# A two-layer graph-attention and mixture-of-experts kernel: layer 1's weight parts prepared in other places

## The chip, the core and the metric

The kernel runs on one core of one Trainium2 chip. A core has five engines with an instruction queue each: TensorE (PE in the profile; its weight loads are PEld), VectorE (DVE), ScalarE (ACT), GpSimd (POOL) and SyncE (SP), and 16 DMA engines that move data between the device memory and the core's own. The metric is the time of one execution in microseconds (us), the median over runs.

## The reference

There are 8192 tokens of 256 numbers, that is 128 graphs of 64 nodes. Two layers of the same structure follow each other, all in f32:

```python
x = x + gnn(layernorm(x), adj, W, a)     # attention inside each graph
x = x + moe(layernorm(x), ...)           # layer 0's moe adds its input once more; layer 1's doesn't

def gnn(h, adj, W, a):
    Wh = h @ W
    e = (Wh @ a1)[:, :, None] + (Wh @ a2)[:, None, :]    # layer 1: e if e > 0 else 0.2 * e
    attention = softmax(where(adj > 0, e, -9e15))
    return elu(attention @ Wh)
```

The mixture (moe) sends each token to the two experts of eight with the largest logits and adds their weighted outputs. An expert is two matrix products with an activation between them (gelu in layer 0, relu in layer 1). Layer 0's experts are 256 by 256 and 256 by 256; layer 1's are 256 by 512 and 512 by 256.

## The kernel before

**Tiles and stages.** The tokens are 64 tiles of 128, in 8 groups of 8 tiles. Each layer has an attention stage, a stage of logits and tables (which token goes to which expert), and an experts' stage. The order of every engine's work is written out by hand, one program for each engine; the engines meet only at semaphores (`wait_ge` and `then_inc`), and each engine takes its instructions in order. So an instruction that waits holds everything behind it on its engine.

**Layer 1's attention.** The experts' outputs of layer 0 lie in the device memory. GpSimd fetches the two rows of each token with indirect DMAs, one for each tile and choice (`gather_outputs`, L606), so 16 a group. The ring they land in holds two groups; from group 2 on GpSimd waits, ahead of every second tile, until TensorE has turned the tiles that lay there before. VectorE adds the rows, weighted, to the tokens (`add_outputs`, L1330), four tiles at a time. ScalarE takes their squares (`squares`, L1058), and VectorE makes the reciprocal roots (`first_rstd`, ending in L1367). TensorE turns the tiles two at a time (`turn_x`, L779), ScalarE copies them (`copy_xT`, L1031), TensorE multiplies with W (`project`, L792), and ScalarE scales the rows (`scale_rows`, L1042). Then the scores are made (`diagonal` on ScalarE, L1050 and L1051; `edges` on TensorE; `leak` on ScalarE, L1065), VectorE makes the softmax, TensorE turns the probabilities in 32 small transposes (`turn_probs`, L814), ScalarE copies them (`copy_probs`, L1078), TensorE applies them (`attend`, L824), and ScalarE and VectorE make elu and add it (`exp_of_rows`, L1086). The loop over groups g runs all of this for group g from the scores on, and the first part for group g+1, interleaved. SyncE stores each finished group (`store_x`, L461).

**Layer 1's weights.** Each weight is used as a sum of two f16 parts. For experts 0 to 3 there are eight parts j = 0 to 7 (two matrices for each expert). SyncE loads part j into one of two f32 buffers of `stage_w` (`load_weights`, L455); ScalarE makes the scaled upper part and scales the buffer (`high_part`, two activations, L1092 and L1093); then the lower part is subtracted (`low_part`, L620 on GpSimd), and the buffer is free for part j+2, for which SyncE waits. In the kernel before, ScalarE makes one upper part in each group g = 0 to 7, GpSimd one lower part behind the gathers of each group from 3 on, and three more at the end. Parts of experts 4 to 7 are prepared later, in another way, which the change leaves alone except for the place of their first two loads. GpSimd also writes two tables of row numbers (`one_hot_rows`, two iotas, L614), which a later stage needs; they stand behind the gathers of group 1. After the last lower part GpSimd makes the lower f16 parts of the tokens for the logits (L654), which TensorE turns (L854).

The layer's experts' stage runs on the same engines afterwards (VectorE's L1748 there makes f16 lower parts of gathered tokens).

Of the kernel before, what the change touches and what calls it, by code (L numbers as in the profile page):

```python
# [11 lines left out]
ALU = mybir.AluOpType  # L12
ACT = mybir.ActivationFunctionType
# [48 lines left out]
def at(n):  # L62

    return n + AHEAD


def build(nc, x_in, adj, W_gnn, a_gnn, router, gate_b, gate_bias, w1, b1, w2, b2, out):

    ctx = ExitStack()
    with ctx:  # L70
# [326 lines left out]
        def _(sp):  # L397
# [45 lines left out]
            for L in range(2):  # L443
# [20 lines left out]
                for g in range(GROUPS):  # L464
                    if L == 0:
                        if g + 2 < GROUPS:
                            load_adj(g + 2)
                        for k in range(2):
                            load_weights(g, k)
                    else:  # L470
                        load_weights(g // 2, g % 2)
                        if g:
                            store_x(g - 1)
                if L == 1:
                    for k in range(2):
                        load_weights(E // 2, k)
                    store_x(GROUPS - 1)
                sp.wait_ge(E_mm[L], at(GROUPS))
                sp.dma_start(b2_bc[:], b2[L].rearrange("(one e) d -> one (e d)", one=1).to_broadcast([P, E * D])).then_inc(b2_in, 16)

# [14 lines left out]
                        fetch_weights(E // 2 + j // 2, j % 2)  # L495

                if L == 0:
                    for s in range(SLOTS[0]):
                        u = s % SU
                        sp.wait_ge(o_ev[L], at(s + 1))  # L500
                        sp.dma_start(yslots[s * SLOT:(s + 1) * SLOT, :].rearrange("(a p) d -> p a d", p=P),
                                     o_sb[:, u * ST * D:(u + 1) * ST * D].rearrange("p (a d) -> p a d", a=ST)).then_inc(stored[u], 16)
# [11 lines left out]
        def _(pool):  # L514
# [59 lines left out]
            for L in range(2):  # L574
# [39 lines left out]
                        nc.gpsimd.iota(t_.rearrange("p (l t) -> p l t", t=2), pattern=[[1, n], [0, 2]], base=0, channel_multiplier=0,  # L614
                                       allow_small_or_imprecise_dtypes=True).then_inc(tables_ready[L], 1)

                def low_part(e, k):
                    stage, hi, lo = weight_parts(L, e, k)
                    pool.wait_ge(high_ready[L], at(e * 2 + k + 1))
                    nc.gpsimd.tensor_tensor(lo, stage, hi, ALU.subtract).then_inc(split_done[L], 1)  # L620

                if L == 0:
                    inverse_root(0)
                    no_edges(0)
                    inverse_root(1)
                    diagonal(0)
                    no_edges(1)
                    later_constants()
                    for g in range(1, GROUPS):
                        diagonal(g)  # L630
                        if g + 1 < GROUPS:
                            inverse_root(g + 1)
                        if g + 1 < GROUPS:
                            no_edges(g + 1)
                        cut_weights(g - 1, 0)
                        cut_weights(g - 1, 1)
                else:
                    for u in range(SU):
                        pool.wait_ge(stored[u], 16 + 16 * (SLOTS[0] // SU))
                    for g in range(GROUPS):  # L640
                        gather_outputs(g)
                        if g == 1:
                            one_hot_rows()
                        if g >= 3:
                            low_part((g - 3) // 2, (g - 3) % 2)
                    for g in range(GROUPS - 3, GROUPS):
                        low_part(g // 2, g % 2)

                y16_4 = y16.rearrange("p (t c) -> p t c", c=2 * D)
                y32_4 = y32.rearrange("p (t d) -> p t d", d=D)  # L650
# [372 lines left out]
        def _(act):  # L1023
# [61 lines left out]
                act.wait_ge(x_done[L], at(4 * g + q - 2))  # L1085
                A(elu_e[(4 * g + q) % 3], bank[6 + q % 2][:], ACT.Exp, bias=plus_one[:]).then_inc(elu_exp[L], 1)  # L1086

            def high_part(L, e, k):

                stage, hi, _ = weight_parts(L, e, k)  # L1090
                act.wait_ge(weights_loaded[k][L], e * 16 + 16)
                A(hi, stage, ACT.Copy, scale=WSCALE)  # L1092
                A(stage, stage, ACT.Copy, scale=WSCALE).then_inc(high_ready[L], 1)  # L1093

            for L in range(2):
                F = HID[L]
                FC = F // P
                if L == 1:
                    squares(0, 0)
                copy_xT(L, 0, 0)  # L1100
                copy_xT(L, 0, 1)
                if L == 1:
                    for j in range(4):
                        scale_rows(L, 0, j)
                    squares(0, 1)
                copy_xT(L, 0, 2)
                copy_xT(L, 0, 3)
# [1 line left out]
                    scale_rows(L, 0, j)  # L1109
                if L == 1:  # L1110
                    diagonal(L, 0)
                    squares(1, 0)
                    leak(0)
                    squares(1, 1)
# [10 lines left out]
                for g in range(GROUPS):  # L1125
# [7 lines left out]
                    if n == GROUPS:  # L1133
                        act.wait_ge(rs2_ready[L], at(1))
                        for q in range(2):
                            normalise(0, q)
                    if L == 1:
                        high_part(L, g // 2, g % 2)
                    if n < GROUPS:
                        if L == 1:  # L1140
                            scale_rows(L, n, 0)
# [109 lines left out]
        def _(dve):  # L1251
# [95 lines left out]
            def first_norm(L, g):  # L1347
# [12 lines left out]
                ch.wait()  # L1360
                ts(r.bitcast(I32), v.bitcast(I32), -0.5, float(ROOT_GUESS), ALU.mult, ALU.add).then_inc(var_ready[0], 1)

            def first_rstd(first, n):

                v, r_, u = (one(c, first, n) for c in ("var", "rstd", "ta"))
# [59 lines left out]
            for L in range(2):  # L1425
# [2 lines left out]

                if L == 1:
                    ch.mark(V.memset(probsT, 0.0))  # L1430
                for g in range(2):
                    for h in range(2):
                        if L == 1:
                            add_outputs(g, h)
                            if g == 0:
                                first_rstd(4 * h, 4)
                        else:
                            first_stats(L, g, h)
                    if L == 0:
                        first_norm(L, g)  # L1440
# [384 lines left out]
```

## Time and profile before

| | |
|---|---|
| median of 3 runs | 1404.93 us (1393.57, 1404.93, 1405.46) |
| the profiled execution | 1409.42 us; span 1407.5 us |
| TensorE busy | 1094.6 us, 78% of the span |
| VectorE | 955.4 us, 68% |
| ScalarE | 548.4 us, 39% |
| GpSimd | 698.0 us, 50% |
| mean granted TensorE clock | 0.87 of full speed |

Busy shares are averages over the stages. What limits a stage is read from the timeline of the engines in it: a row gives the start in the span, the busy time, the engine and line, the operation, what it writes and reads, how many of the same kind followed each other, and in brackets the idle time just before it with what ended that time. "issue" is time in which the engine waited for nothing that the profile shows; "remote" marks a wait whose end the profile doesn't put down to any instruction of the core.

### The profile page before, as it was taken

Reading aid. Unit: us, or ns where it says so; the run is one execution under the profiler, and the core shown is the slowest. Engines: PE = TensorE matmul, PEld = TensorE weight load, DVE = VectorE, ACT = ScalarE, POOL = GpSimd, SP = SyncE. Lnnn points to the kernel's source line nnn. Section 1 sums busy time; section 2 is a strip of 40 time slices with the busy share of each in tenths; the row PEclk is TensorE's granted clock in tenths of the full one; section 3 lists DMA queues with packets and bytes.
Section 4 is the critical chain, followed back from the end, with each engine's and each line's share of the span. In section 5 each row is a group of like instructions: output and inputs, shape, how many; then the busy total and the mean of one; then the engine's idle time right before and its main releaser. Section 6 shows DMA issues by size and latency. Waiting matters only on the chain.

```text
span 1407.5 us, 31668 instructions
## 1 busy us (share of the span) xinstructions
PE 1094.6 (78%) x9392; PEld 897.7 (64%) x9409; DVE 955.4 (68%) x1888; ACT 548.4 (39%) x1231; POOL 698.0 (50%) x754
## 2 busy tenths in 40 slices
PE   6999572589999962657677586489999998799995
PEld 5777461468888852445556472377889886587784
DVE  5788888847777742557888888756666654466664
ACT  3666575422222211556767574022222221122221
POOL 4577474155555527546761370142543115767662
PEclk9999755589999985788888758599999998899998
DMA  9211241045555543224443653565766534444430
GB/s 284 55 45 40 89 165 45 15 123 154 163 161 153 164 132 101 69 81 133 131 135 83 170 185 94 47 168 159 201 191 179 139 99 136 118 124 124 124 111 12
DMA packets 126095, 172.53 MB, mean 123 GB/s; under 512 B 35109, under 2 KB 94000, under 8 KB 125744
## 3 DMA queue, kind: packets, MB, share of 16 engines
q0 software_dynamic: 28288, 83.03, 21.9%
q1 hardware_dynamic: 89504, 88.22, 20.5%
q10 hardware_dynamic: 8208, 0.07, 1.0%
q8 instruction: 53, 0.87, 0.3%
q14 instruction: 42, 0.34, 0.1%
HBM read 100.87 MB, written 71.44 MB: 122 GB/s over the span
## 4 chain that ended last, share of the span: by engine, by line
PE 54%; issue 20%; DVE 9%; ACT 5%; POOL 5%; another core or an unknown queue 4%; DMA 2%; DVEq 1%; POOLq 0%; ACTq 0%; SPq 0%
PE bank L985 20%; PE bank L999 19%; PE bank L792 6%; PE bank L968 4%; POOL WREG L654 2%; ACT b_bc L1058 2%; PE bank L824 2%; DVE arena L1676 1%; PE bank L814 1%; ACT b_bc L1050 1%; DVE arena L1677 1%; DVE stats L1320 1%; DVE arena L1681 1%; PE bank L779 1%
## 5 line engine op out<-in xcount | busy, mean ns | idle before, releaser
L1229 ACT ACTIVATE arena<-bank,b1T 128x256 f32<-128x256 f32 (+1 forms) x464 | 176.0, 457 | 563.9 <-PE bank L985 360.9
L985 PE MATMUL bank<-arena,WREG 128*128 128x256 f16 (+1 forms) x2784 | 323.6, 268 | 23.9 <-issue 21.1
L999 PE MATMUL bank<-WREG,arena 128*128 x2544 | 310.2, 276 | 32.6 <-issue 26.2
L999 PEld LDWEIGHTS bank<-WREG,arena 128*128 128x128 f16 x2544 | 247.8, 99 | 77.2 <-issue 44.6
L985 PEld LDWEIGHTS bank<-arena,WREG 128*128 x2784 | 252.2, 99 | 65.3 <-issue 35.8
L1746 DVE CAST arena<-arena 128x1024 f16<-128x1024 f32 (+1 forms) x140 | 84.2, 602 | 186.6 <-ACT arena L1229 135.1
L678 POOL DMA_INDIRECT arena<-split_tokens,gather_row x136 | 130.1, 957 | 139.9 <-PE bank L968 60.1
L792 PE MATMUL bank<-wg_sb,arena 128*128 128x258 f32 x512 | 144.4, 430 | 47.8 <-ACT arena L1031 33.1
L606 POOL DMA_INDIRECT WREG<-expert_outputs,pos_both x128 | 126.5, 988 | 102.7 <-PE bank L779 42.2
L689 POOL DMA_INDIRECT X<-token_rows,gather_row x72 | 74.3, 1032 | 174.0 <-DMA first_rows<-X 81.1
L792 PEld LDWEIGHTS bank<-wg_sb,arena 128*128 128x128 f32 x512 | 104.4, 213 | 73.6 <-ACT arena L1031 37.8
L1748 DVE TENSOR_TENSOR arena<-arena 128x1024 f16<-128x1024 f32 (+1 forms) x140 | 135.4, 967 | 4.8
L1758 DVE SCALAR_TENSOR_TENSOR arena<-bank,b_bc 128x512 f32<-128x512 f32 (+1 forms) x152 | 97.1, 645 | 55.5 <-PE bank L999 31.3
L689 POOL DMA_INDIRECT X<-first_rows,gather_row x72 | 76.2, 1059 | 91.0 <-DMA first_rows<-X 50.0
L1740 DVE COPY arena<-bank 128x1024 f16<-128x1024 f16 x140 | 95.5, 683 | 25.8 <-PE bank L968 11.5
L706 POOL DMA_INDIRECT out<-X,scatter_row x72 | 79.8, 1109 | 51.0 <-DVE X L1771 31.7
L1042 ACT ACTIVATE arena<-bank,minus_one,cols 128x258 f32<-128x258 f32 x128 | 71.1, 565 | 74.0 <-remote 27.0
L654 POOL TENSOR_TENSOR WREG<-WREG 128x512 f16<-128x512 f32 x64 | 75.3, 1187 | 45.8 <-DVE WREG L1456 45.8
L824 PE MATMUL bank<-arena 128*128 128x256 f32 x256 | 72.5, 417 | 16.4 <-ACT arena L1078 11.2
L854 PE MATMUL bank<-ident,WREG 128*128 128x128 f16 x512 | 63.4, 301 | 18.1 <-POOL WREG L654 16.8
L1330 DVE SCALAR_TENSOR_TENSOR X<-WREG,cols,X 128x256 f32<-128x256 f32 x128 | 65.5, 570 | 17.3 <-DMA WREG<-expert_outputs,pos_both 13.6
L1410 DVE SCALAR_TENSOR_TENSOR X<-bank,X 128x512 f32<-128x512 f32 x64 | 43.8, 684 | 43.8 <-ACT arena L1086 42.5
(211 smaller groups left out, 1526.2 us busy)
## 6 DMA issues: line engine op xcount, KB each, us to landing
first_rows<-X SPq DMA_DIRECT2D x72, 257.0 KB, 4.7
expert_outputs<-arena SPq DMA_DIRECT2D x68, 256.0 KB
X<-in_x SPq DMA_DIRECT2D x16, 512.0 KB, 6.0
split_tokens<-WREG SPq DMA_DIRECT2D x16, 512.0 KB, 2.9
stage_w<-in_L_ffn_W SPq DMA_DIRECT2D x16, 512.0 KB
token_rows<-X SPq DMA_DIRECT2D x8, 1024.0 KB
token_rows<-WREG SPq DMA_DIRECT2D x16, 512.0 KB, 3.7
stage_w<-in_L_ffn_w SPq DMA_DIRECT2D x16, 256.0 KB, 2.8
```

The lines of the kernel that those rows point to most:

```text
L606: nc.gpsimd.indirect_dma_start(out=ring0[:, o:o + D], out_offset=None, in_=yslots, in_offset=bass.IndirectOffsetOnAxis(ap=pos_i[k][:, t:t ...
L654: nc.gpsimd.tensor_tensor(y16_4[:, 2 * q:2 * q + 2, D:2 * D], y32_4[:, 2 * (q % 4):2 * (q % 4) + 2, :], y16_4[:, 2 * q:2 * q + 2, 0:D], AL ...
L678: nc.gpsimd.indirect_dma_start(out=gat[:, u * 512:(u + 1) * 512], out_offset=None, in_=table, in_offset=bass.IndirectOffsetOnAxis(ap=gathe ...
L689: nc.gpsimd.indirect_dma_start(out=token_row(ST * j + a, 0, ROW), out_offset=None, in_=first_rows if f else token_rows, in_offset=bass.Ind ...
L792: last = mm(Wh_bank(t), xT[:, b:b + P], wg(L, c, 0, WA), start=c == 0, stop=c == KC - 1)
L824: last = mm(bank[6 + q % 2][:, a * D:(a + 1) * D], probsT[:, j * P:(j + 1) * P], Wh[g % 2][:, j * WA:j * WA + D], start=True, stop=True)
L985: last = mm(hb, w1_at(L, ea, wh, kc, fc), tT[:, tb:tb + width], start=n == 0, stop=n == 3 * KC - 1)
L999: last = mm(ob[a], hsrc[:, h0:h0 + P], w2_at(L, e[a % len(e)], wh, fc), start=fc == 0 and n == 0, stop=fc == FC - 1 and n == 2)
L1229: ins = A(hid[:, h0:h0 + width], bank[2 + 2 * (u % 2) + fc // 2][:, b0:b0 + width], ACT.Gelu if L == 0 else ACT.Relu, bias=cut(b1T, ea * F ...
L1740: V.tensor_copy(tT[:, (u % 2) * 4 * SLOT:(u % 2 + 1) * 4 * SLOT], bank[u % 2][:].bitcast(F16)).then_inc(T_ev[L], 1)
L1748: tt(hid_lo[:, hb:hb + FC * SLOT], hid[:, hb:hb + FC * SLOT], hid_hi[:, hb:hb + FC * SLOT], ALU.subtract).then_inc(h_split[L], 1)
L1758: ins = stt(o_sb[:, o0:o0 + width].rearrange("p (a d) -> p a d", d=D), bank[6 + u % 2][:, a * width:(a + 1) * width].rearrange("p (a d) -> ...
```

## The change

Layer 1's weight parts 0 to 7 are loaded and split in the same buffers with the same arithmetic, in other places of the programs:

- SyncE loads parts 0 and 1 in layer 0, after its last weight has been split; parts 2 to 5 stand ahead of the first store of layer 1's attention, parts 6 and 7 and the next two loads behind the stores of groups 1, 3, 5 and 6.
- ScalarE makes upper parts 0 and 1 after layer 0's last products, part 2 ahead of the second squares, part 3 behind the first diagonal, and parts 4 to 7 in groups 1, 3, 5 and 6.
- VectorE makes lower parts 0 to 3 ahead of and between its first four additions; GpSimd makes parts 4, 5 and 6 behind the gathers of groups 3, 5 and 7, and part 7 after that.
- GpSimd writes the row numbers after the last lower part.

```diff
@@ SyncE: loads and stores @@
-                        load_weights(g // 2, g % 2)
-                        if g:
-                            store_x(g - 1)
-                if L == 1:
-                    for k in range(2):
-                        load_weights(E // 2, k)
-                    store_x(GROUPS - 1)
+                        if g == 0:
+                            for j in range(2, 6):
+                                load_weights(j // 2, j % 2)
+                        store_x(g)
+                        j = {1: 6, 3: 7, 5: E, 6: E + 1}.get(g)
+                        if j:
+                            load_weights(j // 2, j % 2)
...
                 if L == 0:
+                    sp.wait_ge(split_done[0], at(2 * E))
+                    for k in range(2):
+                        n, src = ((HID[1] // P, w2[1].rearrange("e (k p) n -> p (e k) n", p=P)) if k else
+                                  (KC, w1[1].rearrange("e (k p) f -> p (e k) f", p=P)))
+                        sp.dma_start(stage_w[:, 2 * HID[1] * k:2 * HID[1] * (k + 1)].rearrange("p (k f) -> p k f", k=n),
+                                     cut3(src, 0, n)).then_inc(weights_loaded[k][1], 16)
                     for s in range(SLOTS[0]):
@@ GpSimd @@
-                def low_part(e, k):
-                    stage, hi, lo = weight_parts(L, e, k)
-                    pool.wait_ge(high_ready[L], at(e * 2 + k + 1))
-                    nc.gpsimd.tensor_tensor(lo, stage, hi, ALU.subtract).then_inc(split_done[L], 1)
+                def low_part(j):
+
+                    stage, hi, lo = weight_parts(1, j // 2, j % 2)
+                    pool.wait_ge(high_ready[1], at(j + 1))
+                    nc.gpsimd.tensor_tensor(lo, stage, hi, ALU.subtract).then_inc(split_done[1], 1)
...
                     for g in range(GROUPS):
                         gather_outputs(g)
-                        if g == 1:
-                            one_hot_rows()
-                        if g >= 3:
-                            low_part((g - 3) // 2, (g - 3) % 2)
-                    for g in range(GROUPS - 3, GROUPS):
-                        low_part(g // 2, g % 2)
+                        if g in (3, 5, 7):
+                            low_part((g + 5) // 2)
+                    low_part(E - 1)
+                    one_hot_rows()
@@ ScalarE @@
                 if L == 1:
+                    act.wait_ge(o_mm[0], at(SLOTS[0]))
+                    high_part(0)
+                    high_part(1)
                     squares(0, 0)
...
                         scale_rows(L, 0, j)
+                    high_part(2)
                     squares(0, 1)
...
                     diagonal(L, 0)
+                    high_part(3)
                     squares(1, 0)
...
-                    if L == 1:
-                        high_part(L, g // 2, g % 2)
+                    if L == 1 and g in (1, 3, 5, 6):
+                        high_part({1: 4, 3: 5, 5: 6, 6: 7}[g])
@@ VectorE @@
+            def low_part(j):
+
+                stage, hi, lo = weight_parts(1, j // 2, j % 2)
+                dve.wait_ge(high_ready[1], at(j + 1))
+                tt(lo, stage, hi, ALU.subtract).then_inc(split_done[1], 1)
...
                     ch.mark(V.memset(probsT, 0.0))
+                    low_part(0)
+                    low_part(1)
                 for g in range(2):
                     for h in range(2):
                         if L == 1:
                             add_outputs(g, h)
                             if g == 0:
                                 first_rstd(4 * h, 4)
+                            if g + h == 1:
+                                low_part(2 + g)
```

GpSimd's queue, from the first gather (L606 before, L612 after) to the end of the attention stage; L620 before and L627 after are lower parts, and the two IOTA rows are the row numbers. Before:

```order
L614 IOTA arena 128x256
L614 IOTA arena 128x288
L606 DMA WREG<-expert_outputs,pos_both 128x256 x32
L620 TENSOR_TENSOR WREG<-stage_w,WREG 128x1024
L606 DMA WREG<-expert_outputs,pos_both 128x256 x16
L620 TENSOR_TENSOR WREG<-stage_w,WREG 128x1024
L606 DMA WREG<-expert_outputs,pos_both 128x256 x16
L620 TENSOR_TENSOR WREG<-stage_w,WREG 128x1024
L606 DMA WREG<-expert_outputs,pos_both 128x256 x16
L620 TENSOR_TENSOR WREG<-stage_w,WREG 128x1024
L606 DMA WREG<-expert_outputs,pos_both 128x256 x16
L620 TENSOR_TENSOR WREG<-stage_w,WREG 128x1024 x4
```

After:

```order
L612 DMA WREG<-expert_outputs,pos_both 128x256 x64
L627 TENSOR_TENSOR WREG<-stage_w,WREG 128x1024
L612 DMA WREG<-expert_outputs,pos_both 128x256 x32
L627 TENSOR_TENSOR WREG<-stage_w,WREG 128x1024
L612 DMA WREG<-expert_outputs,pos_both 128x256 x32
L627 TENSOR_TENSOR WREG<-stage_w,WREG 128x1024 x2
L620 IOTA arena 128x256
L620 IOTA arena 128x288
```

The row numbers have moved from behind the gathers of group 1 (with 32 gathers ahead of them and 32 behind) to the end, and instead of a lower part behind each group from 3 on there is one behind groups 3 and 5 and two behind group 7: the first 64 gathers stand without anything between them, and so do the gathers of groups 4 and 5, and of 6 and 7.

ScalarE's queue, at the turn from layer 0's experts to layer 1's first group; L1058 (after: L1063) are the squares, L1031 (L1036) the copies of turned tiles, L1042 (L1047) the scaled rows, and L1097 and L1098 after are an upper part. Before:

```order
L1058 ACTIVATE b_bc,cols<-X,cols 128x256 x4
L1031 ACTIVATE arena<-bank 128x512 x2
L1042 ACTIVATE arena<-bank,minus_one,cols 128x258 x4
L1058 ACTIVATE b_bc,cols<-X,cols 128x256 x4
L1031 ACTIVATE arena<-bank 128x512 x2
L1042 ACTIVATE arena<-bank,minus_one,cols 128x258 x4
```

After:

```order
L1097 ACTIVATE WREG<-stage_w 128x1024
L1098 ACTIVATE stage_w<-stage_w 128x1024
L1097 ACTIVATE WREG<-stage_w 128x1024
L1098 ACTIVATE stage_w<-stage_w 128x1024
L1063 ACTIVATE b_bc,cols<-X,cols 128x256 x4
L1036 ACTIVATE arena<-bank 128x512 x2
L1047 ACTIVATE arena<-bank,minus_one,cols 128x258 x4
L1097 ACTIVATE WREG<-stage_w 128x1024
L1098 ACTIVATE stage_w<-stage_w 128x1024
L1063 ACTIVATE b_bc,cols<-X,cols 128x256 x4
```

Two upper parts now stand ahead of the first squares and one between the first scaled rows and the second squares.

VectorE's queue, at the first two groups' additions (L1330 before, L1340 after; L1338 and L1348 prepare the mean); L1377 after is a lower part. Before:

```order
L1330 SCALAR_TENSOR_TENSOR X<-WREG,cols,X 128x256 x4
L1330 SCALAR_TENSOR_TENSOR X,cols<-WREG,cols,X 128x256 x4
L1338 TENSOR_SCALAR cols<-cols 128x4
L1330 SCALAR_TENSOR_TENSOR X<-WREG,cols,X 128x256 x4
L1330 SCALAR_TENSOR_TENSOR X,cols<-WREG,cols,X 128x256 x4
```

After:

```order
L1377 TENSOR_TENSOR WREG<-stage_w,WREG 128x1024
L1340 SCALAR_TENSOR_TENSOR X<-WREG,cols,X 128x256 x4
L1340 SCALAR_TENSOR_TENSOR X,cols<-WREG,cols,X 128x256 x4
L1348 TENSOR_SCALAR cols<-cols 128x4
L1377 TENSOR_TENSOR WREG<-stage_w,WREG 128x1024
L1340 SCALAR_TENSOR_TENSOR X<-WREG,cols,X 128x256 x4
L1340 SCALAR_TENSOR_TENSOR X,cols<-WREG,cols,X 128x256 x4
```

The lower parts 2 and 3 stand ahead of the additions of group 1's first and second half; parts 0 and 1 stand earlier, ahead of group 0's additions.

## Rows read from the trace of the kernel before

**Rows 1.** The first line of the page: span and instructions.
```profile
span 1407.5 us, 31668 instructions
```

**Rows 2.** Busy time by stretch: PE, PEld, DVE, ACT, POOL, PEclk, DMA share, GB/s.
```profile
230.00:270.00 40.00, 14.97 (x114) 12.16 (x114) 38.64 (x57) 31.85 (x65) 0.00 (x0) 0.50 0.00 1
```

**Rows 3.** Timeline of GpSimd: start, us, instruction, count, idle before and releaser.
```profile
560.53 3.17 POOL L614 IOTA arena<- 128x256 bf16 x2
...
583.19 0.94 POOL L606 DMA_INDIRECT WREG<-expert_outputs,pos_both  x1 [7.48 <-PE bank L779]
...
602.47 0.95 POOL L606 DMA_INDIRECT WREG<-expert_outputs,pos_both  x1 [0.30 <-issue]
...
650.21 0.94 POOL L606 DMA_INDIRECT WREG<-expert_outputs,pos_both  x1 [8.22 <-PE bank L779]
...
660.74 2.14 POOL L620 TENSOR_TENSOR WREG<-stage_w,WREG 128x1024 f16<-128x1024 f32 x1
...
699.72 0.94 POOL L606 DMA_INDIRECT WREG<-expert_outputs,pos_both  x1 [1.76 <-PE bank L779]
...
709.72 2.14 POOL L620 TENSOR_TENSOR WREG<-stage_w,WREG 128x1024 f16<-128x1024 f32 x1
...
738.56 4.22 POOL L620 TENSOR_TENSOR WREG<-stage_w,WREG 128x1024 f16<-128x1024 f32 x2
...
785.27 2.27 POOL L654 TENSOR_TENSOR WREG<-WREG 128x512 f16<-128x512 f32 x2
```

**Rows 4.** Timeline of ScalarE.
```profile
551.39 0.56 ACT L1042 ACTIVATE arena<-bank,minus_one,cols 128x258 f32<-128x258 f32 x1 [9.92 <-remote]
561.91 0.57 ACT L1042 ACTIVATE arena<-bank,minus_one,cols 128x258 f32<-128x258 f32 x1 [9.95 <-remote]
565.45 0.56 ACT L1042 ACTIVATE arena<-bank,minus_one,cols 128x258 f32<-128x258 f32 x1 [2.98 <-remote]
...
588.41 1.04 ACT L1093 ACTIVATE stage_w<-stage_w 128x1024 f32<-128x1024 f32 x1
...
606.17 1.19 ACT L1078 ACTIVATE arena<-bank 64x512 f32<-64x512 f32 x2 [11.39 <-remote]
...
662.01 1.19 ACT L1078 ACTIVATE arena<-bank 64x512 f32<-64x512 f32 x2 [2.52 <-remote]
...
673.74 0.60 ACT L1065 ACTIVATE arena<-bank 128x512 f32<-128x512 f32 x1 [1.38 <-remote]
...
711.17 0.56 ACT L1042 ACTIVATE arena<-bank,minus_one,cols 128x258 f32<-128x258 f32 x1 [0.90 <-remote]
...
723.47 0.69 ACT L1086 ACTIVATE arena<-bank,plus_one 128x512 f32<-128x512 f32 x1 [1.52 <-remote]
...
739.77 0.60 ACT L1031 ACTIVATE arena<-bank 128x512 f32<-128x512 f32 x1 [0.87 <-remote]
```

**Rows 5.** Timeline of TensorE.
```profile
594.08 1.15 PE L814 MATMUL bank<-ident,arena 64*64 64x64 f32 x32
...
656.16 1.98 PE L792 MATMUL bank<-wg_sb,arena 128*128 128x258 f32 x8 [0.99 <-ACT arena L1042]
...
658.51 1.15 PE L814 MATMUL bank<-ident,arena 64*64 64x64 f32 x32
...
708.30 0.60 PE L779 MATMUL bank<-ident,X 128*128 128x128 f32 x4
...
736.35 0.60 PE L779 MATMUL bank<-ident,X 128*128 128x128 f32 x4
```

**Rows 6.** Timeline of VectorE.
```profile
568.01 0.17 DVE L1367 TENSOR_SCALAR cols<-cols 128x4 f32<-128x4 f32 x1 [12.24 <-ACT b_bc L1058]
...
637.33 2.18 DVE L1330 SCALAR_TENSOR_TENSOR X<-WREG,cols,X 128x256 f32<-128x256 f32 x5
...
738.51 6.27 DVE L1330 SCALAR_TENSOR_TENSOR X<-WREG,cols,X 128x256 f32<-128x256 f32 x5
```

**Rows 7.** VectorE by line and form, 900 to 1407: count, busy, mean ns, idle.
```profile
L1748 DVE TENSOR_TENSOR arena<-arena 128x1024 f16<-128x1024 f32 x72 | 88.2, 1225 | 2.5
```

More of the change, by code:

```diff
@@ L1086, in exp_of_rows, with high_part @@
                 A(elu_e[(4 * g + q) % 3], bank[6 + q % 2][:], ACT.Exp, bias=plus_one[:]).then_inc(elu_exp[L], 1)
-            def high_part(L, e, k):
-                stage, hi, _ = weight_parts(L, e, k)
-                act.wait_ge(weights_loaded[k][L], e * 16 + 16)
+            def high_part(j):
+                stage, hi, _ = weight_parts(1, j // 2, j % 2)
+                act.wait_ge(weights_loaded[j % 2][1], j // 2 * 16 + 16)
                 A(hi, stage, ACT.Copy, scale=WSCALE)
-                A(stage, stage, ACT.Copy, scale=WSCALE).then_inc(high_ready[L], 1)
+                A(stage, stage, ACT.Copy, scale=WSCALE).then_inc(high_ready[1], 1)
             for L in range(2):
```

## The prediction, made before the kernel was run

> **What bounds it.** The profiled execution has a span of 1407.5 us [rows 1]; with what lies around the span it is 1409.4 us, 4.5 above the median of the three runs shown (1404.9). Terms below are differences, so I add their sum to either.
>
> The change works in one stage, layer 1's attention, from the first gather of the experts' rows to the first logits. I read it in the order of who waits: the timeline of GpSimd, then of ScalarE, then of TensorE and VectorE. GpSimd's rows are runs of gathers, one every 1.26 us: 16 of them without a break from 583.19 to 602.47 + 0.95 = 603.4 [rows 3]. Such a run begins when TensorE has turned a group's first tiles and ends before the second half of the next group, so it covers the second half of one group g and the first half of the next. Behind groups 3 to 7 a lower weight part (L620, 2.1 us) stands between the halves, as at 660.74 and 709.72.
>
> ScalarE's rows show why that matters. Its idle time ends with "remote", the mark of a signal without a releaser in time. Each of these is a signal that TensorE should have given earlier. TensorE ended its 32 small transposes (L814) at 594.08 + 1.15 = 595.2 [rows 5], and ScalarE, which waits for nothing but these, went on at 606.17, 11 us later and 2.75 after the last gather of that run of 16 [rows 4]. In the next but one run the same transposes ended at 659.66; ScalarE went on at 662.01, 1.3 us after GpSimd turned from gathers to the lower part at 660.74. Likewise 711.17 (1.45 after 709.72), 739.77 (1.2 after 738.56) and 561.91 (1.4 after the run of 32 ended at 560.53). My reading: while GpSimd issues gathers without a break, signals of TensorE that come some 9 us into the run are held, and they pass 1.2 to 1.5 us after it pauses. The lower part between two halves is such a pause. In this stage the end is set by a chain of signals between TensorE, ScalarE and VectorE; GpSimd is not late with any gather, it waits for TensorE's turns.
>
> **The change, part by part.** *Loads.* Parts 0 and 1 (1 MB) move from behind layer 0's last store to the time of layer 0's tables, where the transfers' share is 0.00 for 40 us [rows 2]: nothing. Later loads stand between row stores on SyncE; each waits for a lower part that is done a group earlier, so no store is held: nothing.
>
> *Before the first gathers land.* ScalarE's upper parts 0 and 1 and VectorE's lower parts 0 and 1 lie in the time in which both wait for gathers: nothing.
>
> *First squares.* Upper part 2 (two activations of 1.04 [rows 4], about 2.0) stands ahead of the second squares. VectorE sat idle for 12.24 us until those squares ended at 568.01 [rows 6], so the 2.0 is on the path: +2.0 for TensorE's next turns and with them for the run of 16 gathers.
>
> *Row numbers.* The two iotas leave the place behind the first 32 gathers (560.53, 3.17 us). Two held signals came at 561.91 and 565.45, the second 1.75 after the iotas. If iotas hold signals as gathers do, their removal gives up to 3.5; if not, 0. The rows don't say which; I take the middle, -1.8. Together with the 2.0 that is **+0.2** (bounds -1.5 to +2.0).
>
> *Upper part 3, lower parts 2 and 3.* Lower parts cost VectorE 1.23 each (a subtraction of the same form takes 1225 ns on VectorE in the experts' stage [rows 7]), and the second waits for upper part 3. All of it comes before the transposes of 594.08, as does the upper part that leaves group 0 (-2.0). What it delays is held until 606.17 anyway: nothing, with a cover of 11 us; without that cover, +2.5 (2 x 1.23, and 2.0 - 2.0).
>
> *Run of groups 4 and 5.* The lower part at 660.74 is gone, so the run from 650.21 becomes one of 16: it lasts 20.2 us as the one from 583.19 did, and ends at 670.4. The transposes' signal then comes at about 671.8 instead of 662.01: +9.8. Against it: the second half's own wait of 1.38 before 673.74 [rows 4] no longer stands (-1.4), and group 2 loses its upper part, for which TensorE idled 0.99 before 656.16 [rows 5] (-1.0). That is **+7** (bounds: -2.4 with no hold, +9.8 with nothing given back). I stay nearer the upper bound, since the only unbroken run of 16 in this stage shows it whole.
>
> *Run of groups 6 and 7.* Likewise from 699.72, unbroken behind 709.72. Here a brake is likely: the 13th gather waits for a signal of TensorE's turns at 708.30 to 708.90, 8.6 to 9.2 us into the run, and in the run that ended at 738.56 the like turns (736.35 + 0.60) were not heard of until 739.77. If that signal is held too, GpSimd itself stops after 12 gathers, at 714.8, and the hold ends at 716.2 instead of 711.17: +5.0; unbroken it would be 721.4, +10.2. The second half's wait of 1.52 before 723.47 [rows 4] goes. Taken: **+4.5** (bounds -1.5 and +8.7).
>
> *Last lower parts.* Two stood behind the last gathers (4.22 us from 738.56). VectorE's additions beside them took 6.27 us [rows 6], the same five records without a lower part 2.18: 2.05 for each. One of the two moves away, and so do those of the two runs above. VectorE then waits for ScalarE again, so I count **-0.5** (bounds -6.1 and 0). Part 7 is now subtracted in group 6, the iotas follow it, and the logits' work on GpSimd can begin some 3 us earlier; but TensorE's first transposes for it (L854) stand behind TensorE's own attention, so that gives nothing.
>
> The Trainium skill, "SBUF — State Buffer", section "Who interferes with whom", says that VectorE with two inputs and a GpSimd instruction that reads share one pair of ports and lock each other out. The 2.05 above agrees. The same section says that only this pair contends, and transfers never hold a compute engine; by that rule the runs' lengths would cost nothing and the sum would be the third or the first rival's, not mine. The eleven microseconds before 606.17 speak against it.
>
> **Sum.** 0.2 + 7 + 4.5 - 0.5 = +11.2. On the profile 1409.4 + 11 = 1420.6; on the median 1404.9 + 11 = **1416 us**. The case's own range is 1408 to 1422.
>
> **Rivals.** *First, not slower: the break is no pause.* The holds would depend on how many signals TensorE sends, not on whether GpSimd stops. The runs then add nothing: 0.2 - 2.4 - 0.5 - 0.5 = -3.2 (of the second run I count a third of its -1.5), so **1402**. For it: the signals of 551.39 and earlier passed inside a run of 32, one of them after 9.92 us [rows 4], so a run doesn't hold for ever. Against it: five releases 1.2 to 1.5 us into a break. It decides as soon as the two runs together add less than 1 us to the waits.
>
> *Second, slower by more: both runs hold to their end.* 0.2 + 9.8 + 8.7 - 0.5 = +18.2, so **1423**. For it: the run from 583.19. Against it: the 13th gather's own wait.
>
> *Third, faster: the lock of VectorE is what counts.* If VectorE's additions set the path in groups 4 to 6, three lower parts less beside them give 3 x 2.05 = 6.1 on top of the first rival: -3.2 - 6.1 + 0.5 = -8.8, so **1396**. For it: the 6.27. Against it: behind the additions VectorE mostly waits for ScalarE.
>
> **How the numbers follow.** The forecast gets 0.50, the first rival 0.23, the second 0.15, the third 0.12. A difference under about 1% can't be told from none here, so the bounds are 1390.9 and 1419.0. Over 1419 lie three quarters of the second rival (0.11) and a quarter of the forecast (0.12): slower 0.23. Below 1390.9 lies a fifth of the third and little of the first, and one of the three runs of before was itself 0.8% lower: faster 0.05. The rest is 0.72. The range goes from the third rival's middle to just above the second's, 1396 to 1424, and leaves out about half of each.
>
> **What would show it.** Right: GpSimd's rows show 16 gathers without a break in the runs of groups 4 and 5 and of 6 and 7; ScalarE has one wait of 8 to 11 us marked remote in the first and of 4 to 10 in the second, each ending 1.2 to 2.8 us after the last gather or a stop; the first lower part of the logits (L654 before, L659 now) starts some 11 us later than 785. Term by term: the squares behind upper part 2 end 0 to 2 us later than 568.0, no wait stands on SyncE's stores, and VectorE's five records behind the last gathers take 4.2 instead of 6.27. Wrong: waits of at most 3 us in both runs, as now; or a stage that ends earlier than 785; or a move of more than 3 us outside the stage.

## The result and the profile after

The changed kernel takes 1420.74 us (median of 10 runs, 1415.38 to 1428.28); the kernel before took 1405.15 in the 10 runs beside it. The ratio is 1.0127, 95% interval 1.0087 to 1.0166: **slower by 1.3%, 15.6 us**. The profiled execution has a span of 1421.1 us, 13.6 more than before.

GpSimd's timeline, for the first and last gathers of the two runs that lost their break (and the 13th of the second), and its first lower part of the logits:

```profile
648.34 1.22 POOL L612 DMA_INDIRECT WREG<-expert_outputs,pos_both  x1 [4.53 <-PE bank L784]
...
667.98 0.94 POOL L612 DMA_INDIRECT WREG<-expert_outputs,pos_both  x1 [0.30 <-issue]
...
713.03 1.07 POOL L612 DMA_INDIRECT WREG<-expert_outputs,pos_both  x1 [4.59 <-PE bank L784]
...
728.54 0.95 POOL L612 DMA_INDIRECT WREG<-expert_outputs,pos_both  x1 [0.30 <-issue]
...
732.29 0.95 POOL L612 DMA_INDIRECT WREG<-expert_outputs,pos_both  x1 [0.30 <-issue]
...
801.27 2.38 POOL L659 TENSOR_TENSOR WREG<-WREG 128x512 f16<-128x512 f32 x2 [16.30 <-DVE WREG L1476]
```

Both runs have 16 gathers without a break, 20.6 and 20.2 us long. Before, a lower part stood behind the eighth at 660.74 and 709.72 [rows 3]. ScalarE's timeline, with three held signals and one (566.39) of the start:

```profile
566.39 0.57 ACT L1047 ACTIVATE arena<-bank,minus_one,cols 128x258 f32<-128x258 f32 x1 [3.66 <-remote]
...
671.45 1.19 ACT L1083 ACTIVATE arena<-bank 64x512 f32<-64x512 f32 x2 [13.63 <-remote]
...
724.49 0.57 ACT L1047 ACTIVATE arena<-bank,minus_one,cols 128x258 f32<-128x258 f32 x1 [2.33 <-remote]
...
736.01 1.19 ACT L1083 ACTIVATE arena<-bank 64x512 f32<-64x512 f32 x2 [8.08 <-remote]
```

Where ScalarE copies the turned probabilities (L1083) it waited 2.52 us at 662.01 [rows 4]; now 13.63, until 2.5 us behind the last gather, and 8.08 in the second run, until 2.8 behind it. TensorE's timeline for the same transposes (L819):

```profile
657.09 1.15 PE L819 MATMUL bank<-ident,arena 64*64 64x64 f32 x32
...
721.66 0.92 PE L819 MATMUL bank<-ident,arena 64*64 64x64 f32 x24
...
724.50 0.27 PE L819 MATMUL bank<-ident,arena 64*64 64x64 f32 x2 [0.49 <-issue]
...
728.03 0.26 PE L819 MATMUL bank<-ident,arena 64*64 64x64 f32 x1 [1.16 <-issue]
```

In the first run all 32 had ended at 658.2, 13.2 us before ScalarE went on. In the second TensorE itself slowed: the last eight came one or two at a time with gaps of 0.4 to 1.2 us, and the signal of the last (728.3) was heard at 736.0. VectorE's timeline, for the end of the first reciprocal roots' wait and the five additions behind the last gathers:

```profile
570.84 0.17 DVE L1383 TENSOR_SCALAR cols<-cols 128x4 f32<-128x4 f32 x1 [19.71 <-ACT b_bc L1063]
...
760.77 4.21 DVE L1340 SCALAR_TENSOR_TENSOR X<-WREG,cols,X 128x256 f32<-128x256 f32 x5
```

These answer to [rows 6]: the squares are done 2.8 us later (the first gather was 1.3 later), and the five additions take 4.21 for 6.27. The first lower part of the logits starts at 801.27 for 785.27 before, 16.0 us later.

### The profile page after: what moved, and what is told of

Its sections match the earlier page's. It is cut to its first block, busy times and chain, and to the rows that moved or that the text cites. A ratio compares the mean times of both kernels' runs of the same rounds, so it can differ in the third digit from the quotient of the medians.

```text
span 1421.1 us, 31669 instructions
## 1 busy us (share of the span) xinstructions
PE 1101.4 (78%) x9392; PEld 903.7 (64%) x9409; DVE 955.9 (67%) x1892; ACT 549.8 (39%) x1231; POOL 686.9 (48%) x750
## 4 chain that ended last, share of the span: by engine, by line
PE 53%; issue 20%; DVE 8%; POOL 6%; another core or an unknown queue 4%; ACT 4%; DMA 3%; SPq 1%; DVEq 1%; POOLq 0%; ACTq 0%
PE bank L990 19%; PE bank L1004 18%; PE bank L797 6%; PE bank L973 4%; PE bank L829 2%; POOL WREG L659 2%; DVE arena L1696 1%; POOL WREG L612 1%; PE bank L926 1%; POOL X L694 1%; ACT b_bc L1063 1%; DMA stage_w<-in_L_ffn_W 1%; PE bank L819 1%; DVE arena L1697 1%
## 5 line engine op out<-in xcount | busy, mean ns | idle before, releaser
L1004 PE MATMUL bank<-WREG,arena 128*128 x2544 | 307.1, 275 | 31.5 <-issue 25.0
L797 PE MATMUL bank<-wg_sb,arena 128*128 128x258 f32 x512 | 152.6, 447 | 53.7 <-ACT arena L1036 42.2
L612 POOL DMA_INDIRECT WREG<-expert_outputs,pos_both x128 | 126.2, 986 | 131.4 <-PE bank L784 66.5
L797 PEld LDWEIGHTS bank<-wg_sb,arena 128*128 128x128 f32 x512 | 109.3, 222 | 82.0 <-ACT arena L1036 45.8
L1047 ACT ACTIVATE arena<-bank,minus_one,cols 128x258 f32<-128x258 f32 x128 | 71.6, 565 | 76.5 <-PE bank L797 28.3
L829 PE MATMUL bank<-arena 128*128 128x256 f32 x256 | 75.8, 434 | 24.8 <-ACT arena L1083 19.9
L829 PEld LDWEIGHTS bank<-arena 128*128 128x128 f32 x256 | 54.9, 219 | 40.4 <-ACT arena L1083 21.5
L859 PE MATMUL bank<-ident,WREG 128*128 128x128 f16 x512 | 63.5, 301 | 17.7 <-POOL WREG L659 16.6
```

Source lines behind the costliest of these rows:

```text
L612: nc.gpsimd.indirect_dma_start(out=ring0[:, o:o + D], out_offset=None, in_=yslots, in_offset=bass.IndirectOffsetOnAxis(ap=pos_i[k][:, t:t ...
L797: last = mm(Wh_bank(t), xT[:, b:b + P], wg(L, c, 0, WA), start=c == 0, stop=c == KC - 1)
L829: last = mm(bank[6 + q % 2][:, a * D:(a + 1) * D], probsT[:, j * P:(j + 1) * P], Wh[g % 2][:, j * WA:j * WA + D], start=True, stop=True)
L1004: last = mm(ob[a], hsrc[:, h0:h0 + P], w2_at(L, e[a % len(e)], wh, fc), start=fc == 0 and n == 0, stop=fc == FC - 1 and n == 2)
```

## The experiments

The table reads the same three lengths from ScalarE's and GpSimd's timelines of every kernel: the stage from the first gather to the end of the last exponent of rows (`exp_of_rows`), and from the end of group 1's and group 3's exponents to the copies of group 2's and group 4's probabilities (these lie in the two runs in question). The ratio is to the kernel before on the same chip; it took 1398.7 us beside the first four of the new kernels, 1388.7 and 1384.6 beside the next two fours, so that times expected against 1405 are to be read as differences. The stage of one and the same kernel differed by 10.4 us (before) and 6.9 us (changed) between two traces, so a smaller difference of two stages says little; the two lengths repeat within 2 us. The diffs show the main lines only; the waits and counts that go with them are left out.

| kernel | ratio, 95% interval | stage, us | to group 2's copy | to group 4's copy |
|---|---|---|---|---|
| before | | 272.7 | 11.8 | 12.0 |
| changed | 1.0127 (1.0087 to 1.0166) | 290.6 | 23.1 | 23.1 |
| row numbers as breaks | 1.0043 (1.0004 to 1.0082) | 274.0 | 11.8 | 12.9 |
| before, lower parts in pairs | 1.0178 (1.0100 to 1.0257) | 293.8 | 23.0 | 23.1 |
| breaks of 0.17 us | 1.0137 (1.0042 to 1.0233) | 282.4 | 19.6 | 23.0 |
| breaks of 0.36 us, first gathers too | 1.0120 (1.0042 to 1.0198) | 291.8 | 23.3 | 23.0 |
| breaks of 0.82 and 1.15 us | 1.0106 (1.0055 to 1.0157) | 284.7 | 22.5 | 22.5 |
| half rows | one run | 279.0 | 19.6 | 22.5 |
| breaks at tiles 26, 40, 56 | 0.9961 (0.9933 to 0.9990) | 253.6 | 11.9 | 11.4 |
| the same, again | 0.9982 (0.9953 to 1.0011) | 256.4 | 11.7 | 11.8 |
| also at tiles 10 and 14 | 0.9959 (0.9927 to 0.9992) | 266.5 | 11.9 | 18.0 |
| before, again | one run | 262.3 | 11.6 | 12.7 |
| changed, again | 1.0133 (1.0093 to 1.0172) | 283.7 | 21.2 | 22.9 |
| before, break at tile 26 | 0.9991 (0.9965 to 1.0018) | 266.8 | 11.9 | 11.7 |

**The break put back, by other work.** The changed kernel with its own iotas in the place of the two lost breaks; every lower and upper part stays where the change put it:

```diff
                         if g in (3, 5, 7):
                             low_part((g + 5) // 2)
+                        if g in (4, 6):
+                            one_hot_rows((g // 2 - 2,))      # one of the two iotas
                     low_part(E - 1)
-                    one_hot_rows()
```

> The changed kernel, with its two iotas of row numbers taken from the end and put behind the gathers of groups 4 and 6, one each; the lower parts stay where the change put them. Theory (a break in GpSimd's gathers releases TensorE's held signals): both runs of 16 become 8 + 8, ScalarE's waits of 13.6 and 8.1 us ahead of its copies of the probabilities go back to 1 to 3 us, and about 9.8 + 10.2 = 20 us go: 1401 us (1396 to 1407). Rival (the lower parts that moved to other engines, the squares or the loads are what costs): the iotas change nothing there, 1421 us (1417 to 1425).

GpSimd's and ScalarE's timelines:

```profile
657.90 1.53 POOL L620 IOTA arena<- 128x256 bf16 x1
...
708.56 1.72 POOL L620 IOTA arena<- 128x288 bf16 x1
```

```profile
659.23 1.19 ACT L1084 ACTIVATE arena<-bank 64x512 f32<-64x512 f32 x2 [2.40 <-remote]
```

The wait of 13.6 is 2.40, and ends 1.33 us behind the start of the iota. Both lengths fall back (23.1 to 11.8, 23.1 to 12.9), and the stage loses 16.6 us. The time went from 1.27% above the kernel before to 0.43%, and the two intervals just miss each other (1.0082 and 1.0087). So most of the loss is the missing break, and iotas, which read nothing, do as well as lower parts: the rival of the expectation falls.

**The break taken away, without the rest of the change.**

```diff
 (the kernel before)
-                        if g >= 3:
-                            low_part((g - 3) // 2, (g - 3) % 2)
-                    for g in range(GROUPS - 3, GROUPS):
-                        low_part(g // 2, g % 2)
+                        if g in (3, 5, 7):
+                            low_part((g - 3) // 2, 0)
+                            low_part((g - 3) // 2, 1)
+                    for k in range(2):
+                        low_part(3, k)
```

> The kernel before, with one edit: GpSimd makes its lower parts in pairs behind the gathers of groups 3, 5 and 7 and at the end, so nothing stands behind groups 4 and 6; all else as before. Theory: each of the two runs of 16 costs about 10 us, so 1405 + 20 = 1425 us (1418 to 1430), with one wait of ScalarE of 8 us or more in each run that ends 1.2 to 2.8 us behind its last gather. Rival (the break is no pause; the change's other edits cost the time): 1405 us (1402 to 1408).

```profile
606.32 1.19 ACT L1079 ACTIVATE arena<-bank 64x512 f32<-64x512 f32 x2 [11.55 <-remote]
...
670.13 1.19 ACT L1079 ACTIVATE arena<-bank 64x512 f32<-64x512 f32 x2 [13.07 <-remote]
...
734.47 1.19 ACT L1079 ACTIVATE arena<-bank 64x512 f32<-64x512 f32 x2 [7.43 <-remote]
```

ScalarE's timeline has three holds now: the one behind group 2 that the kernel before always had, and two new ones. The stage is 21.1 us longer than the first trace of before, the time 1.8% above it. This one edit costs as much as the whole change, within the two intervals.

**Shorter breaks.** Three kernels give the same places a shorter instruction of GpSimd (an iota of fewer numbers, written over later; the second kernel has them ahead of tiles 4, 8 and 12 as well):

```diff
+                def short_break(n):
+                    nc.gpsimd.iota(lanes[:, 0:n], ...).then_inc(tables_ready[1], 1)
...
                     for t in range(g * GT, (g + 1) * GT):
+                        if t in (40, 56):
+                            short_break(n)
```

> The changed kernel, with a very short instruction of GpSimd (an iota of 16 numbers for each partition, written over later) behind the gathers of groups 4 and 6. If any break releases the signals, however short: as with the iotas of full size, 1401 us. If the release needs the 1.2 to 1.5 us that passed behind the last gather in the kernel before: the waits stay at 13 and 8 us and the time at 1421 us. In between, about 1410 us, if a short break lets through a part of what is held.

> The changed kernel, with five breaks (an iota of 256 numbers for each partition, some 1.6 us, written over at the end): ahead of tiles 4, 8 and 12, which cuts the first 32 gathers into four runs of 8, and ahead of tiles 40 and 56 as in the run with row numbers as breaks. Theory: the first waits of ScalarE in this stage (9.1 and 9.9 us, ended near 551.7 and 562.2 while the first 32 gathers were issued) are held signals too; released at a break they lose some 5 us each, against 3 x 1.6 us of later gathers: about 5 us less than the run with the row numbers as breaks, 1396 us. Rival (the first gathers themselves are late, and ScalarE waits for their rows): the breaks add 5 us, 1406 us.

> The changed kernel with a break of about 0.75 us behind the gathers of group 4 and one of about 1.1 us behind those of group 6 (iotas of 62 and 92 lanes, written anew at the end). A break of 0.36 us released nothing, one of 1.5 us all. If a break must outlast the 1.2 to 1.5 us that a release takes, both runs keep their waits of 13 and 8 us: 1421 us. If 1.1 us are enough, only the first run keeps it: 1411 us. If 0.75 us are enough: 1402 us.

GpSimd's and ScalarE's timelines of the third of them, with the last transposes of each run from TensorE's between:

```profile
650.52 0.82 POOL L611 IOTA arena<- 128x124 bf16 x1
...
712.28 1.15 POOL L611 IOTA arena<- 128x184 bf16 x1
```

```profile
656.41 0.28 PE L832 MATMUL bank<-ident,arena 64*64 64x64 f32 x2 [1.13 <-issue]
...
715.76 0.28 PE L832 MATMUL bank<-ident,arena 64*64 64x64 f32 x2 [0.40 <-issue]
```

```profile
663.70 1.19 ACT L1096 ACTIVATE arena<-bank 64x512 f32<-64x512 f32 x2 [6.67 <-remote]
...
725.16 1.19 ACT L1096 ACTIVATE arena<-bank 64x512 f32<-64x512 f32 x2 [8.78 <-remote]
```

The iota of the second kernel took 0.36 us, not 1.6, so it says nothing on the first gathers. With 0.17, 0.36, 0.82 and 1.15 us the lengths stay at 19.6 to 23.3 us, where 1.53 and 1.72 us (above) brought them to 11.8 and 12.9. This does not give the length that a break needs, which the expectations asked for: at all six places the break was over 2.5 to 7.5 us before TensorE ended its transposes. In the third kernel the breaks ended at 651.3 and 713.4, the transposes at 656.7 and 716.0. The signal that mattered had not been sent, and the break could not release it. A short break behind the end of the transposes was not run.

In the first of these kernels GpSimd stopped by itself behind 12 gathers in both runs, for a signal of TensorE's turns:

```profile
659.96 0.94 POOL L624 DMA_INDIRECT WREG<-expert_outputs,pos_both  x1 [2.37 <-remote]
```

Even so the two lengths are 19.6 and 23.0 us: there TensorE's transposes themselves took 7.1 and 9.5 us, for 1.15 in a piece.

**Bytes or descriptors.** A descriptor is a written order to the DMA engines for one transfer. The changed kernel with gathers of 128 numbers for 256, into a ring that GpSimd clears first; half of layer 0's expert outputs is left out:

```diff
-                                out=ring0[:, o:o + D], out_offset=None, in_=yslots,
+                                out=ring0[:, o:o + D // 2], out_offset=None, in_=yslots.rearrange("r (h d) -> (r h) d", h=2),
```

> The changed kernel, but each gather of layer 1's attention fetches 128 numbers of a row instead of 256 (512 bytes for 1024; as many descriptors), into a ring that GpSimd clears first; half of the experts' outputs of layer 0 is left out, so only this stage's rows are to be read, some 8 us later in the span. If the making of descriptors by GpSimd holds the signals, gathers still start every 1.25 us and the two runs of 16 hold ScalarE 8 to 14 us, as in the changed kernel. If the bytes in flight hold them, the waits shrink to half or less.

```profile
705.27 1.14 POOL L612 DMA_INDIRECT WREG<-expert_outputs,pos_both  x1 [1.66 <-PE bank L786]
```

```profile
728.16 1.19 ACT L1085 ACTIVATE arena<-bank 64x512 f32<-64x512 f32 x2 [11.92 <-remote]
```

A gather still takes 0.95 us and the next starts 1.25 later; the second run, unbroken, holds ScalarE 11.92 us (its transposes had ended at 716.7, 11.5 us earlier), and the first stops by itself behind 12. The bytes are not it. Nor is it the DMA engines' time as a whole: between 510 and 790 us the gathers' queue moved 8.40 MB for 16.79, in 32 packets a gather for 48, and its packets took 11.6% of the 16 engines' time for 21.7%. That leaves GpSimd's writing of the descriptors, which no run isolates. The Trainium skill, "Perfetto Trace Analysis", section "DMA Instruction — SWDGE (GPSIMD)", says that such a row ends when the descriptors are written, not when the data has moved; that the rows stayed as long with half the bytes agrees.

**Where more could be had.** Breaks of 1.5 us in the changed kernel, at tiles 40 and 56 as above and in the run behind group 2, then in the first gathers too:

```diff
                     for t in range(g * GT, (g + 1) * GT):
+                        if t in (26, 40, 56):
+                            short_break(128)
```

The second kernel has `(10, 14, 26, 40, 56)`; the iota writes each of the 128 numbers twice.

> The changed kernel with breaks of 1.5 us (an iota of the row numbers of 128 lanes, written anew at the end) ahead of tiles 26, 40 and 56: the two that the row numbers gave, and one more in the run behind group 2, after 12 of its 16 gathers. In the run with the row numbers as breaks TensorE ended its 32 transposes at 598.9 us there, and ScalarE went on at 605.9, behind the last gather. Theory: the break at about 599.0 lets the signal through at 600.3, 5.6 us earlier: 1396 us (1391 to 1401), 0.4% below the run with the row numbers. Rival (what follows waits for the gathers, which are now 1.7 us later): 1402 to 1404 us.

> As the run with the break ahead of tile 26, with two more breaks in the first 32 gathers, ahead of tiles 10 and 14 (after 20 and 28 gathers, at about 546 and 557 us). TensorE's first four signals of that stretch were sent by 541 to 546 us and seen at 551, 562 and 566. Theory: they are seen by 547.5 and 559, and the stage starts 5 us earlier at least: 1390 us (1385 to 1396). Rival (the first 32 gathers, now 3.4 us later, are what the second group waits for): 1400 us.

GpSimd's and ScalarE's timelines of the first:

```profile
599.26 1.53 POOL L611 IOTA arena<- 128x256 bf16 x1
```

```profile
600.27 1.19 ACT L1096 ACTIVATE arena<-bank 64x512 f32<-64x512 f32 x2 [1.74 <-remote]
```

The first does what was expected: ScalarE goes on at 600.27, 1.0 us into the break, for 605.9 in the kernel with the row numbers as breaks, and its stage is the shortest of all. Its gain over the kernel before (0.4%, in the repetition 0.2%) is at the edge of what can be told. The breaks in the first gathers missed by their sum, though not at the start. The third of ScalarE's first waits ended 39.9 us behind the first gather, for 44.4 without these breaks:

```profile
559.55 0.56 ACT L1060 ACTIVATE arena<-bank,minus_one,cols 128x258 f32<-128x258 f32 x1 [4.36 <-remote]
```

By the first diagonal the gain was gone (57.0 us behind the first gather for 56.5); between them lie new waits of ScalarE marked remote, beside the next gathers, the first of 2.96 us at 567.41. Then TensorE took 6.1 us for group 0's transposes instead of 1.3, and their copy came 83.5 us behind the first gather, for 79.0. That kernel also shows a break that came too early for a signal: the transposes ended at 702.8, 1.2 us behind the break. Its timelines of GpSimd and ScalarE:

```profile
700.03 1.53 POOL L611 IOTA arena<- 128x256 bf16 x1
```

```profile
708.97 1.19 ACT L1096 ACTIVATE arena<-bank 64x512 f32<-64x512 f32 x2 [5.88 <-remote]
```

**The two kernels again, and the kernel before with a break,** all on one chip:

```diff
 (the kernel before)
+                        if t == 26:
+                            nc.gpsimd.iota(lanes.rearrange("p (l t) -> p l t", t=2), pattern=[[1, P], [0, 2]], ...)
```

> The kernel before, unchanged, for a trace from the chip of the next three runs. It tells how far a stage's length moves from one execution to the next: from the first gather to the end of the last exponent of rows it was 272.7 us in the first trace. If the holds follow from the order of the instructions, it is 270 to 276 us again, with one hold of 11 us behind group 2.

> The changed kernel, unchanged. If the holds behind groups 4 and 6 follow from the order of the instructions, the same stage takes 287 to 293 us (290.5 in its first trace), 13 to 23 more than the kernel before on this chip, and the time is 1.1 to 1.5% above it. If the first trace had a bad draw, the stage is 280 us or less and the time within 0.7%.

> The kernel before with one edit: a break of 1.5 us (the 128 row numbers written once more) ahead of tile 26, after 12 of the 16 gathers that had no break; all else as before. Theory: the hold of 11 us that ended at 606.2 ends near 600.5, and the stage is 5 to 6 us shorter: 0.4% faster than before (0.994 to 0.998). Rival (what made the run with a break at tile 26 faster was the change's other edits): no difference, 0.999 to 1.002.

> The changed kernel with breaks ahead of tiles 26, 40 and 56, once more, beside the kernel before with its one break on the same chip. If the breaks alone make its gain over the kernel before, it ends within 0.2% of that one. If the change's other edits (loads earlier, four lower parts by VectorE, fewer lower parts beside VectorE's additions) are worth something once the breaks are there, it is 0.3 to 0.8% below it.

The changed kernel has its two holds again, its stage is 21.3 us longer than that of the kernel before, and its ratio repeats (1.0133). The stage of the kernel before came out at 262.3 us, 8 below the lowest that was expected: its hold behind group 2 repeats (11.20 us for 11.39), other waits do not. The kernel before with a break missed. GpSimd's, TensorE's and ScalarE's timelines:

```profile
597.81 1.52 POOL L604 IOTA arena<- 128x256 bf16 x1
```

```profile
598.53 0.27 PE L818 MATMUL bank<-ident,arena 64*64 64x64 f32 x2 [1.19 <-issue]
```

```profile
605.79 1.19 ACT L1082 ACTIVATE arena<-bank 64x512 f32<-64x512 f32 x2 [6.64 <-remote]
```

The last transpose ended at 598.8, one microsecond into the break, and its signal was held for the last four gathers after all. In the kernel of the same place that worked, the transposes had ended at 593.6 and the break began at 594.7 (the repetition). But a signal sent late in a break is not always held. The third break of that repetition, in the timelines of GpSimd, TensorE and ScalarE:

```profile
697.68 1.52 POOL L611 IOTA arena<- 128x256 bf16 x1
```

```profile
698.76 0.24 PE L832 MATMUL bank<-ident,arena 64*64 64x64 f32 x1 [0.54 <-issue]
```

```profile
699.24 1.18 ACT L1096 ACTIVATE arena<-bank 64x512 f32<-64x512 f32 x2
```

This signal was sent at 699.0, 1.3 us into the break, and ScalarE went on 0.24 us later. Over all kernels, in the runs of groups 2 and 3, 4 and 5, and 6 and 7, 14 breaks of 1.5 us or more ended at least 0.1 us after the transposes had. In 13 of them ScalarE went on 0.2 to 1.4 us after the later of two moments, the start of the break and the end of the transposes. The one at 597.81 is the fourteenth, held 7.0 us; why it failed stays open. So it is not settled whether the change's other edits are worth anything once the breaks are there.

## Why the prediction was right, and where it was not

Forecast were 1416 us, a range of 1396 to 1424 and a cause. The cause is shown: the break put back takes most of the loss away, the break taken out of the kernel before makes it. The size fell short, 11 for 15.6 (the time lies 1.3% above, and "slower" had 0.23). By its steps, with the times counted from each trace's first gather:

- **Loads, first upper and lower parts: nothing.** Group 0's copy of probabilities came 0.5 us earlier than before (607.0 - 521.9 against 606.2 - 520.6). Held.
- **First squares and row numbers: +0.2.** It was +1.6 at the squares (570.84 against 568.01, less 1.27). The part on the iotas failed: without them the signal of 566.39 came only 0.3 us earlier, for the 1.8 counted.
- **Run of groups 4 and 5: +7, its signal at 671.8.** The signal came at 671.45, which puts the kernel 8.2 us behind the old one there. That the time fits is partly luck. The length from group 1's exponents to the copy grew by 11.3 us, not 9.8, as the signal passed 2.5 us behind the last gather and not 1.4. Against that the run began 3.1 us earlier, which no term had: ScalarE's wait of 3.05 us before 641.51 in the kernel before was 0.30 in the changed one. And the 1.4 us that were to be won back behind the signal did not come: by the end of group 3 the kernel stood 11.5 us behind, for 7.2 forecast. Why was not separated.
- **Run of groups 6 and 7: +4.5. This step failed.** It counted on the 13th gather's wait for TensorE's turns to stop GpSimd at 12 (its own terms, 5.0 - 1.5, give 3.5; 4.5 was taken). The 13th started at 728.54 with 0.30 us of idle time put down to issue, since the turns' signals had come through in the middle of the run (ScalarE's 724.49, 11.5 us into it). So the hold lasted to the end, as in the second rival: 23.1 for 12.0 us, +11.1. And where GpSimd did stop at 12 (breaks of 0.17 us, half rows), the lengths were 19.6 to 23.0, so the brake would have saved little.
- **Last lower parts: -0.5.** The five additions took 4.21 us, as forecast. Behind group 4's copy the stage won back 4.8 us in the first pair of traces (22.63 to 17.86) and nothing in the second (21.4 and 21.3), inside the bounds of -6.1 and 0.
- **Outside the stage** a move of more than 3 us was named as a sign against the forecast: from the end of the logits' lower parts on, the changed kernel took 5.5 us less (3.6 in the second pair). The two traces of the kernel before differ there by 8.7 (565.2 and 556.5), so this can't be put down to the change.

The first rival (no hold) falls with the two kernels on the breaks, the third (VectorE's lock) too: the lock is there, 2.06 us for each lower part by the five additions (6.27 less 4.21), which agrees with the Trainium skill, "SBUF — State Buffer", section "Who interferes with whom"; but the loss came and went with iotas, which read nothing. By that section's rule that only this pair contends the length of the runs would cost nothing; the two kernels show that here it costs some 10 us a run.

What came is the second rival, both runs held to their end, which had 0.15: its sum of +18.2 stands against 17.9 measured to the end of the exponents (290.6 for 272.7). That the time still ended 5 us from the forecast is luck in part: errors of +4.3 up to group 3 and +6.6 in the second run stand against -4.3 behind it and the 5.5 us less outside the stage. The first lower part of the logits starts 16.0 us later, for some 11 forecast.

## What to carry to other kernels

Where other engines pass signals while GpSimd issues indirect gathers, cut the gathers into runs of eight or so with some 1.5 us of GpSimd's own work (shorter cuts were not tried at a fitting moment), and put the cut where the signal that matters is sent before the cut is over. Then read from the trace whether it passed, since one such cut failed. Work on GpSimd that looks idle or in the way may be such a cut: before moving it, look at which engine's wait ends just behind it. Read these waits from the engine that waits ("remote") against the end of the run of gathers, since GpSimd itself shows no lateness.

## What the runs showed of the hardware

Beside runs of 16 gathers of 128 rows, one every 1.25 us, a signal of TensorE reached ScalarE up to 13.2 us late, and TensorE's own transposes came one or two at a time, 0.4 to 1.2 us apart. With half the bytes it was 11.5 us late. Breaks of 1.5 to 2.1 us released signals already sent within 0.2 to 1.4 us, 13 times of 14; breaks of 0.17 to 1.15 us came before the signal was sent, so they show no shortest length. Some signals passed in the middle of a run (at 11.5 us of 20.2), so the hold is not absolute; what makes it was not found.
